# Counting the edges of a graph: window stores by ScalarE with the shared node carried by TensorE, one-hots of four tiles per comparison

**Trace summary.** One profiled execution on the slowest core, in us unless ns is written; L12 is line 12 of the kernel. 1 busy time (PEld: TensorE's weight loads), 2 busy tenths in 40 slices (PEclk: granted clock), 3 DMA queues, 4 the chain that ended last, 5 costly groups with the idle time before them and its releaser, 6 DMA issues.

```text
span 3237.1 us, 53369 instructions
## 1 busy us (share of the span) xinstructions
PE 2208.6 (68%) x12935; PEld 1776.7 (55%) x12936; DVE 1775.2 (55%) x4809; ACT 524.5 (16%) x1778; POOL 1973.3 (61%) x2151
## 2 busy tenths in 40 slices
PE   1677778786776666666677764277777777777773
PEld 1111113775735566556566664277767776777673
DVE  7888886445445343434343435255555555555557
ACT  0544445232220000000000001011111111111101
POOL 2877771000017777777777773677777777777760
PEclk7555557897886666666666566555555555555555
DMA  3000000000063222222222221322322222222210
GB/s 55 0 0 0 0 0 0 1 1 0 0 196 60 58 61 58 60 57 60 57 59 60 58 58 39 106 70 70 82 70 70 70 81 70 70 70 81 60 41 20
DMA packets 184999, 164.07 MB, mean 51 GB/s; under 512 B 136910, under 2 KB 151099, under 8 KB 184955
## 3 DMA queue, kind: packets, MB, share of 16 engines
q0 software_dynamic: 51584, 107.40, 13.4%
q1 hardware_dynamic: 133371, 56.12, 7.0%
HBM read 146.00 MB, written 17.41 MB: 50 GB/s over the span
## 4 chain that ended last, share of the span: by engine, by line
POOL 36%; issue 21%; PE 14%; DVE 14%; PEld 6%; DMA 4%; DVEq 4%; SPq 0%; ACT 0%; POOLq 0%; PEldq 0%; ACTq 0%
POOL arena L561 20%; POOL arena L579 15%; PEld ps L1453 6%; PE ps L1602 5%; DMA arena<-tab,idx_two 3%; DVE arena L897 3%; DVE arena L749 2%; PE ps L1603 2%; DVEq L889 1%; PE ps L1490 1%; PE ps L1409 1%; DVE arena L905 1%; DVE arena L1144 1%; PE ps L1445 1%; PE ps L1511 1%
## 5 line engine op out<-in xcount | busy, mean ns | idle before, releaser
L561 POOL DMA_INDIRECT arena<-tab,idx_two x806 | 774.1, 960 | 701.5 <-issue 695.4
L579 POOL DMA_INDIRECT arena<-tab,idx_two x806 | 861.5, 1069 | 300.6 <-issue 292.6
L1409 PE MATMUL ps<-arena 128*128 128x128 f32 x3224 | 692.1, 390 | 333.1 <-DMA arena<-tab,idx_two 228.0
L1409 PEld LDWEIGHTS ps<-arena 128*128 128x128 f32 x3224 | 612.9, 288 | 412.5 <-issue 412.4
L1602 PE MATMUL ps<-arena 128*128 128x128 f32 x1660 | 639.5, 489 | 100.2 <-DVE ps L1254 52.1
L883 DVE TENSOR_SCALAR arena<-wide,rel 128x256 f32<-128x256 f32 x806 | 253.9, 388 | 556.4 <-PE ps L1409 556.2
L1602 PEld LDWEIGHTS ps<-arena 128*128 128x128 f32 x1660 | 445.8, 329 | 117.7 <-issue 113.6
L1603 PEld LDWEIGHTS ps<-arena 128*128 128x128 f32 x1660 | 453.5, 333 | 0.0
L1511 PE MATMUL ps<-arena 128*128 128x350 bf16 x806 | 307.0, 486 | 140.2 <-DVE arena L897 95.2
L526 POOL TENSOR_SCALAR arena<-wide_b,arena 128x128 bf16<-128x128 bf16 x496 | 312.3, 643 | 93.0 <-PE ps L1511 79.9
L1603 PE MATMUL ps<-arena 128*128 128x4 f32 x1660 | 354.7, 284 | 0.0
(11 more groups left out here) (217 smaller groups left out, 1804.3 us busy)
## 6 DMA issues: line engine op xcount, KB each, us to landing
arena<-tab,idx_two POOLq DMA_INDIRECT x1612, 2.5
arena<-dst_lo_row SPq DMA_DIRECT2D x31, 832.0 KB
tab<-arena SPq DMA_DIRECT2D x26, 512.0 KB, 2.6
arena<-in_edge_attr_dram SPq DMA_DIRECT2D x30, 208.0 KB, 3.9
tab<-arena SPq DMA_DIRECT2D x1, 1716.0 KB, 9.8
arena<-in_dst_dram SPq DMA_DIRECT2D x4, 338.0 KB
out_dram<-X SPq DMA_DIRECT2D x1, 896.0 KB
out_dram<-X SPq DMA_DIRECT2D x1, 640.0 KB
```

The source lines that it names most:

```text
L561: pool.indirect_dma_start(out=xg[:, k, :], out_offset=None, in_=tab2, in_offset=bass.IndirectOffsetOnAxis(ap=idx_two[:, s, k:k + 1], axis= ...
L579: pool.indirect_dma_start(out=xg3[s][:, k, :], out_offset=None, in_=tab3, in_offset=bass.IndirectOffsetOnAxis(ap=idx_two[:, s, k:k + 1], a ...
L1409: return pe.matmul(acc[:, bass.ds(b * P + w * P, P)], one, xg[:, k, :], start=False, stop=False, skip_group_check=True)
```

**Starting point.**

| what | before |
|---|---|
| time, median of 3 runs (lowest to highest) | 3245.13 us (3243.15 to 3248.11) |
| the profiled execution: its own time, its span | 3238.9 us, 3237.1 us |
| set-up until the count loop's first one-hot | 0 to 83.04 us |
| count loop: first one-hot to the end of the last addition | 83.04 to 512.46 us |
| 83 to 300 us (217 us): busy PE / VectorE / ScalarE / GpSimd | 153.63 / 189.84 / 108.92 / 169.93 us, TensorE clock granted 0.50 |
| 505 to 540 us: granted TensorE clock | 0.81 |
| GpSimd's zeroing of `count` (128x20000 int32) | 16.76 us, from 43.04 us |

**Computes.**

```python
deg  = segment_sum(ones_like(dst), dst, num_segments=n)
...
msg  = h[row] * norm[:, None]
agg  = segment_sum(msg, col, num_segments=n) + b          # layer 0
...
agg_sum = segment_sum(x[src], dst, num_segments=n)        # layer 1
```

**Change tried.** VectorE makes all one-hots, of the windows and of the sources, for four tiles by one `tensor_tensor` comparison each, with fp16 operands and bf16 results, laid out with the tile as innermost index (7 comparisons of each kind in a chunk, the last of two tiles). GpSimd has no part in the loop. The bank's numbers are no longer added to `count`: ScalarE copies each bank over the window, in the order of the pairs, and a later window replaces what it overlaps. The one destination that a pair shares with the tile before it is kept by a third matmul of 25 columns into the same bank, from the earlier tile's source one-hot and a small one-hot `carry_oh`, which VectorE makes once per chunk. Window codes are now destination-major (`code * HI + hi`). The zeroing of `count` moves from GpSimd's memset to four ScalarE copies, ahead of ScalarE's part of the first layer norm. VectorE has about eight more set-up operations.

```diff
+            act.wait_ge(ready["index_cols"], 1)
+            act.wait_ge(s_scr, 16 * (2 * G + 4))
+            cells = count.rearrange("p b d -> p (b d)").bitcast(FP)
+            for c in range(0, HI * BW // 4, 5000):
+                act.activation(cells[:, c:c + 5000].rearrange("p (n z) -> p n z", z=500),
+                               zeros[:, 0:500].unsqueeze(1).broadcast_to([P, 10, 500]), ACT.Copy).then_inc(s_cnt0, 1)
             std("c0", "ln0")
...
+            def store_pairs(i):
+                for p in range(NP):
+                    if p % 4 == 0:
+                        bases = nc.values_load_multi_w_load_instructions(
+                            base_row[0:1, bass.ds(i * NP + p, min(4, NP - p))],
...
+                    act.wait_ge(s_pm, NP * (i + 1) + p + 1)
+                    act.wait_ge(s_pa, NP * (i + 1) + p)
+                    act.activation(count[:, :, bass.ds(bases[p % 4], W)],
+                                   ps[:, (p % 8) * BK:(p % 8) * BK + HI * W].rearrange("p (w b) -> p b w", b=HI),
+                                   ACT.Copy).then_inc(s_pa, 1)
...
+            before = carry_code[:, 1:T // 2]
+            tt(before, c3[:, 0:T // 2 - 1, 1], ps[:, 1:T // 2], ALU.is_equal)
+            step(dve.scalar_tensor_tensor(before, h3[:, 0:T // 2 - 1, 1], 1.0, before, ALU.add, ALU.mult))
...
-            def pair_onehots(i, p):
-                dve.wait_ge(s_pm, NP * i + p + 1)
-                for k in (2 * p, 2 * p + 1):
-                    last = dve.tensor_scalar(pair_oh[k % 2][:, p, :], wide_c[:, :], code[:, bass.ds(i * K + k, 1)], None,
-                                             ALU.is_equal)
...
-                dve.tensor_tensor(window, window, ps[:, (p % 8) * BK:(p % 8) * BK + HI * W].rearrange("p (b w) -> p b w", w=W),
-                                  ALU.add).then_inc(s_pa, 1)
...
+            def carry_onehots(i, s):
+                dve.wait_ge(s_pm, NP * i)
+                dve.tensor_tensor(carry_oh[s], wide_carry, carry16[:, bass.ds(i * 14, 14)].unsqueeze(1).broadcast_to([P, HI, 14]),
+                                  ALU.is_equal).then_inc(s_cy, 1)
+
+            def quad_onehots(i, q):
+                n = min(4, K - 4 * q)
+                dve.wait_ge(s_pm, NP * i + 2 * q + (3 if n == 4 else 2))
+                dve.tensor_tensor(pair_oh[q], wide_pair[:, :, 0:n],
+                                  code16[:, bass.ds(i * K + 4 * q, n)].unsqueeze(1).broadcast_to([P, HI * W, n]), ALU.is_equal)
+                dve.tensor_tensor(src_oh[q], wide_src[:, :, 0:n],
+                                  slo16[:, bass.ds(i * K + 4 * q, n)].unsqueeze(1).broadcast_to([P, P, n]),
+                                  ALU.is_equal).then_inc(s_po, 1)
...
+                    bank = (p % 8) * BK
+                    for k in (2 * p, 2 * p + 1):
+                        pe.matmul(ps[:, bank:bank + HI * W], src_oh[k // 4][:, :, k % 4], pair_oh[k // 4][:, :, k % 4],
+                                  start=(k % 2 == 0), stop=False)
+                    k = (2 * p - 1) % K
+                    pe.matmul(ps[:, bank:bank + HI], src_oh[k // 4][:, :, k % 4], carry_oh[s][:, :, p],
+                              start=False, stop=True).then_inc(s_pm, 1)
```

More of the change, by code:

```diff
@@ L68 @@
 BW = HI * P
-BY_ACT = [1, 4, 6, 9, 11]
-BY_POOL = [p for p in range(NP) if p not in BY_ACT]
+QUADS = (K + 3) // 4
 SLAB = (12 * P, 13 * P)
@@ L154, in build, with of_hn @@
         deg_row = arena[0:1, 0:BW]
[L155 to L160, removed]
-        assert at <= ARENA - HI * BW // 4
-        pair_oh = [arena[:, a:a + NP * HI * W // 2].bitcast(BF).rearrange("p (s n) -> p s n", s=NP) for a in pair_at]
+        at = 2 * NPAD
+        src_oh = [carve(P * min(4, K - 4 * q) // 2).bitcast(BF).rearrange("p (n k) -> p n k", n=P) for q in range(QUADS)]
+        pair_oh = [carve(HI * W * min(4, K - 4 * q) // 2).bitcast(BF).rearrange("p (n k) -> p n k", n=HI * W)
+                   for q in range(3, QUADS)]
+        assert at <= ARENA - HI * BW // 4
+        at = 0
+        pair_oh = [carve(HI * W * 2).bitcast(BF).rearrange("p (n k) -> p n k", n=HI * W) for q in range(3)] + pair_oh
+        assert at <= NPAD
+        Hn_flat = Hn[:, :, :].rearrange("p b d -> p (b d)")
+        used = 0
+        def of_hn(n, dt):
+            nonlocal used
+            used += n
+            return Hn_flat[:, used - n:used].bitcast(dt)
+        wide_pair = of_hn(HI * W * 2, F16).rearrange("p (n k) -> p n k", k=4)
+        wide_src = of_hn(P * 2, F16).rearrange("p (n k) -> p n k", k=4)
+        wide_carry = of_hn(HI * 14 // 2, F16).rearrange("p (n k) -> p n k", k=14)
+        carry_oh = [of_hn(HI * 14 // 2, BF).rearrange("p (n k) -> p n k", k=14) for _ in range(2)]
+        code16 = of_hn(T // 2, F16)
+        slo16 = of_hn(T // 2, F16)
+        carry16 = of_hn(IT * 14 // 2, F16)
+        carry_code = of_hn(T // 2, FP)
         sq = oh.rearrange("p k w -> p (k w)")[:, 0:NPAD].rearrange("p (b d) -> p b d", d=D)
@@ L217, in build @@
         io_c = sb("io_c", [P, HI * W], I32)
-        wide_c = sb("wide_c", [P, HI * W], F16)
         total = sb("total", [1, 1])
@@ L338, in build @@
         s_cnt0 = sem("counts_zeroed")
[L339 to L344, removed]
+        s_po = sem("quad_onehots")
+        s_cy = sem("carry_onehots")
         s_pm = sem("pair_multiplied")
-        s_pa = sem("pair_added")
+        s_pa = sem("pair_stored")
         s_sl = [sem(f"slab_ready{n}") for n in range(2)]
@@ L509, in _ @@
             pool.memset(ones_b[:, :], 1.0).then_inc(s_io, 1)
[L510 to L524, removed]
-                    for k in (2 * p, 2 * p + 1):
-                        last = pool.tensor_scalar(src_oh[:, k, :], wide_b[:, 0:P], slo_buf[:, k:k + 1], None, ALU.is_equal)
-                    last.then_inc(s_so, 1)
             def gather(r, n, m, table, indices):
@@ L623, in cast_for_degrees @@
                                ACT.Copy).then_inc(s_sl[0], 1)
-            std("c0", "ln0")
-            act.wait_ge(ready["h0"], 1)
-            act.wait_ge(ready["index_cols"], 1)
-            act.sem_inc(s_ao, 1)
-            with act.Fori(0, IT) as i:
[L631 to L644, removed]
+            act.wait_ge(ready["index_cols"], 1)
@@ new lines, in _ @@
+            act.wait_ge(s_scr, 16 * (2 * G + 4))
[3 more added lines that the diff above has]
+                               zeros[:, 0:500].unsqueeze(1).broadcast_to([P, 10, 500]), ACT.Copy).then_inc(s_cnt0, 1)
+            std("c0", "ln0")
+            act.wait_ge(s_base, 32)
+            act.wait_ge(s_cnt0, HI * BW // 20000)
+            act.sem_inc(s_pa, NP)
@@ new lines, in store_pairs @@
+            def store_pairs(i):
[3 more added lines that the diff above has]
+                            base_row[0:1, bass.ds(i * NP + p, min(4, NP - p))],
+                            engines=(mybir.EngineType.Activation,), min_val=0, max_val=N - 1,
+                            skip_runtime_bounds_check_because="destinations are nodes")[1]
+                    act.wait_ge(s_pm, NP * (i + 1) + p + 1)
[3 more added lines that the diff above has]
+                                   ACT.Copy).then_inc(s_pa, 1)
@@ L645, in _ @@
+            with act.Fori(0, IT) as i:
+                store_pairs(i)
             act.wait_ge(ready["counted"], 1)
@@ L792, in _ @@
             dve.sem_inc(s_qd, 1)
-            dve.sem_inc(s_pa, NP)
             dve.sem_inc(s_eau, 2)
@@ L807, in _ @@
             dve.wait_ge(s_io, 7)
-            step(dve.tensor_copy(wide_c[:, :], io_c[:, :]))
+            step(dve.tensor_copy(wide_pair, io_c[:, :].unsqueeze(2).broadcast_to([P, HI * W, 4])))
+            step(dve.tensor_copy(wide_src, io_c[:, 0:P].unsqueeze(2).broadcast_to([P, P, 4])))
+            step(dve.tensor_copy(wide_carry, io_c[:, 0:HI].unsqueeze(2).broadcast_to([P, HI, 14])))
             step(dve.tensor_copy(part[:, :], io_p[:, :]))
@@ L849, in _ @@
             c3 = code[:, :].rearrange("p (n w) -> p n w", w=2)
+            h3 = hi.rearrange("p (n w) -> p n w", w=2)
+            before = carry_code[:, 1:T // 2]
+            tt(before, c3[:, 0:T // 2 - 1, 1], ps[:, 1:T // 2], ALU.is_equal)
+            step(dve.scalar_tensor_tensor(before, h3[:, 0:T // 2 - 1, 1], 1.0, before, ALU.add, ALU.mult))
+            step(dve.memset(carry_code[:, 0:1], 0.0))
+            step(dve.memset(carry16, 0.0))
+            step(dve.tensor_scalar(carry16.rearrange("p (i k) -> p i k", k=14)[:, :, 0:NP],
+                                   carry_code.rearrange("p (i k) -> p i k", k=NP), 1.0, None, ALU.subtract))
+            step(dve.tensor_copy(slo16, slo))
+            step(dve.memset(src_oh[QUADS - 1], 0.0))
             tt(c3, c3, across(ps[:, 0:T // 2], 2), ALU.subtract)
@@ L853, in _ @@
             tt(inside[:, :], inside[:, :], in_tmp, ALU.mult)
-            step(dve.scalar_tensor_tensor(code[:, :], hi[:, :], float(W), code[:, :], ALU.mult, ALU.add))
```

(29 more changed lines are left out.)

**Predicted.** ScalarE's chain of stores was taken to bound the count loop at 10.7 us a chunk. From 3245 us, 99 for the loop and 9 for the set-up were taken off: 3137 us, 8 in 10 between 3095 and 3185.

**Effect.** Run time went down by 3.9%.

The changed kernel takes 3119.03 us (3117.89 to 3121.73, 4 runs) against 3246.55 us (3243.15 to 3248.11, 4 runs): a ratio of 0.961, 95% interval 0.9593 to 0.9626, some 127 us less.

| stretch | before | after | change |
|---|---|---|---|
| set-up, until VectorE's first one-hot | 83.04 us | 73.03 us | -10.0 us |
| count loop, to the end of the last addition or store | 429.4 us, 13.85 a chunk | 315.8 us, 10.19 a chunk | -113.6 us |
| the rest of the program | 2724.6 us | 2727.8 us | +3.2 us |

The account below looks back on a forecast made before the run.

Parts of the forecast that it names:

- 99 us from the loop: Count loop, 31 chunks: from 13.9 us a chunk to 10.7, 31 x 3.2 = 99 us saved.
- 9 us from the set-up: Set-up: ScalarE zeroes in about 18 us, first square near 62 instead of 70.03 us; 9 us saved, VectorE's new work counted.
- The comparison's price: VectorE in the count loop: 16-bit two-source comparison at half the fp32 price of some 1.04 ns an element.
- the way in which, by the prediction, the kernel could have ended slower: Count loop: fp16 comparison at fp32 price, 15.9 us of VectorE a chunk, 62 us more, 3298 us; slower given 0.06.
- VectorE's sum: Count loop: 12,778 elements a chunk in 15 operations, 6.7 + 15 x 0.17 = 9.2 us a chunk.
- ScalarE's chain: Count loop: stores one after another plus register loads and jump, 10.7 us a chunk, setting the pace.
- The store itself: ScalarE, count loop: 0.22 us fixed, 0.3 for 350 elements, 0.19 waiting for its forerunner; 0.71 us a pair.
- The 1.5 us a chunk for register loads and the jump: ScalarE, count loop: some 1.5 us a chunk added to the stores for register loads and the jump.
- TensorE's clock: Count loop: at 0.50 clock about 0.58 us for 700 columns and 0.1 for the carry, 9.1 a chunk, less if clock rises.
- mostly idle: Count loop before the change: VectorE sets the pace at 1.07 us a pair, TensorE mostly idle behind its one-hots.

**Why the prediction was right, and where it missed.**

The forecast was 3137 us, between 3095 and 3185, as the sum of 99 us from the loop and 9 us from the set-up. The kernel took 3119.03 us. Direction, cause and range held; the kernel ended 18 us below the sum. By the two traces the loop gave 15 us more than forecast and the set-up 1, while the rest of the program took 3 back; most of what remains is that the profiled execution of the kernel before (3238.9 us) was faster than the median from which the sum set out (3245 us). Of the steps, one term came near by luck, and what was said of TensorE was wrong.

**Main cause.** Before the change VectorE set the loop's pace at 13.85 us a chunk of 13 pairs, with two window one-hots and one addition a pair. The change takes the addition away and makes all one-hots, the sources' too, for about 7.7 us a chunk; ScalarE's stores then set the pace at 10.19 us. That is 113.6 of the 120.4 us between the two traces. With the additions put back on VectorE and the new one-hots kept, the kernel took 3280.1 us (one run), above the 3246.55 us of the kernel before; so in this form the one-hots of four tiles gain nothing without the store by ScalarE. About 50 us of that run come from additions standing next to each other; that part is an estimate from its trace, and without them the run would be near 3230 us, with the set-up's gain in it.

The reverse, ScalarE's stores beside the old one-hots, was not run. In the kernel before, from 90 to 480 us, ScalarE made source one-hots:

```profile
L637 ACT ACTIVATE arena<-wide,arena 128x128 bf16<-128x128 f32 x286 | 99.1, 393 | 197.1 <-PE ps L1511 196.5
L641 ACT ACTIVATE arena<-arena,ones 128x128 bf16<-128x128 bf16 x287 | 97.3, 386 | 0.0
```

That is 196.4 of 390 us, 7.0 us a chunk. With 13 stores of 0.49 us it would be 13.3 us of work a chunk, and with the whole chain of 10.19 us 17.2: by this estimate ScalarE could gain little or nothing on the 13.85 before unless the new one-hots freed it.

**The comparison's price.** The step that the two-source comparison in 16 bits costs half of the fp32 one held: 888 ns against 1603 for 1400 elements, once the window codes alone were put in fp32. That run took 3189.86 us (one run), 71 us more than the changed kernel. A comparison at the fp32 price was the way in which, by the prediction, the kernel could have ended slower, at 3298 us; with the window comparisons alone at that price a chunk took 12.49 us, still less than the 13.85 before. The Trainium skill, page "VectorE: DVE Perf Modes", section "The perf-mode tier table (the rule you actually need)", gives `tensor_tensor` in SBUF twice the rate with 16-bit data that it has with fp32; by that rule, the trace agrees (1.8 times), and one fp32 source of two was enough to lose it.

**VectorE's sum** was too high, 9.2 us a chunk against 7.7, since 0.17 us was added for each instruction though one begins before the last has ended: 1.13 us from start to start for two comparisons of 0.89 and 0.42 us. It did not matter, as VectorE no longer sets the pace.

**ScalarE's chain** was named as the new limit, at 10.7 us a chunk, and is: 10.19. The store itself was mis-sized, 0.71 us a pair forecast and 0.65 measured on average from start to start (0.62 to 0.73; 0.49 for the store and 0.17 of waiting after its forerunner's end). The 1.5 us a chunk for register loads and the jump was put down without a row, and came near the measured 1.6 by luck: 1.3 of it is a loss that the prediction did not know. Three chunks of four lose 0.6 us at each of three loads of four registers. With the places of the windows stored so that all of these loads begin at a multiple of 16 bytes, loads and jump cost 0.3 us a chunk, and the kernel took 3079.69 us, 39 us less than the changed kernel, at 8.90 us a chunk. That ScalarE and not TensorE sets the pace is shown by that run, and by another, with one-hots made for two tiles at a time, in which TensorE's pair fell from 0.67 us to between 0.36 and 0.64: the kernel stayed at 3119.54 us, and the gaps between ScalarE's stores stayed the same to 0.03 us.

**TensorE's clock** was the wrong step. The prediction gave a pair 0.68 us at the granted clock of 0.50, 1.2 GHz, and less if the clock rose; its 9.1 us a chunk is more than 13 times that, 8.8, and 8.5 was measured. The clock rose, to 1.00 (2.4 GHz) in whole stretches of the loop and 0.81 to 0.88 on average, and the pair stayed at 0.67 us. With the window codes in fp32, at a mean granted clock of 0.53, it took 0.66: in the four-tile layout the higher clock shortens nothing. Nor was TensorE "mostly idle" before the change, as the prediction put it: it was busy for 280.0 of 390 us, and 89.3 of its 110.7 idle us were waits for window one-hots. Neither moved the forecast, as ScalarE's chain was the longer in it.

**The set-up** gained 10.0 us against a forecast of 9. In the kernel before, one of three VectorE operations of 128x4 stood for 16.88 us while GpSimd's zeroing ran for 16.76; after, the three took 0.76 us, and VectorE's work beside ScalarE's zeroing of 17.15 us was not held (a sum over 1792 elements took 2.02 us, as before). No run put GpSimd's zeroing back alone, so this rests on the two traces. Why the rest of the profiled execution is 3.2 us longer stays open.

**What to carry to other kernels.**

When the engine that sets the pace carries two kinds of work, give one of them to an engine that can read the same buffers and has the time, or is given it (here VectorE took over ScalarE's one-hots): the gain ends where that engine's chain, its waits for itself and its register loads included, becomes the longest. Where two engines are nearly as long, do not go by the share that the chain of waits gives to each: look for the engine that keeps standing still for the other (here TensorE, about 2 us in three chunks of four), and shorten one of the two to see. Count start to start, not duration, and look for a pattern that repeats every second or fourth round: here it pointed at addresses.

**What the runs showed of the hardware that was not expected.**

- Loading four registers on ScalarE from a row in SBUF held the next store by 0.6 us more when the load did not begin at a multiple of 16 bytes of the row. In the changed kernel the gaps (1.24 and 1.55 us from start to start instead of 0.63 and 0.95) appear in three chunks of four, also in those (2, 6, 10, ...) whose loads begin at a multiple of 8 bytes; with all loads at multiples of 16 they are gone and the loop is 40 us shorter (315.8 to 275.8 us).
- With bf16 operands 8 bytes apart, a pair (two matmuls of 350 columns and one of 25) took TensorE 0.67 us at a mean granted clock of 0.99 in the run with aligned loads, and 0.66 at 0.53 in the run with fp32 codes. With operands 4 bytes apart it took 0.36 us at 1.00 and 0.61 to 0.64 at 0.50. So the wider spacing costs little at the lower clock and nearly half of the rate at the higher. Both operands of the two wide matmuls were spaced so; no run tells which of them counts. The Trainium skill, page "Advanced Engine Details and Errata", section "SBUF Cachelines", says that SBUF needs at least two accesses to a line of 16 bytes to keep full speed; with 8 bytes between elements there are two, and the matmul was slowed all the same. The measurement decides here.
